# Three chunks' normalisation moved into the last chunk, and paced TensorE fillers

## The chip, the cores and the metric

One Trainium2 chip, one program on its 8 cores (two dies of four). Each core computes 128 of the 1024 output rows and reads the tokens before them. The time is the device time in microseconds (us) of the slowest core.

## The reference

`x` is (2, 512, 256). The result is two post-normalised layers:

```
x = layernorm(x + attention(x))
x = layernorm(x + feed_forward(x))

attention, for each of 16 heads (128 channels), tokens in order:
    err = S k_t - v_t
    S   = a_t * S - beta_t * err (x) k_t
    o_t = S q_t
    o   = (o - mean(o)) * rsqrt(var(o) + 1e-5) * ln_g + ln_b     # over the 128 channels of a head
    attention = (o * sigmoid(x Wg)) Wo

feed_forward:
    z = x W_syn + b_syn                   # 1024 columns
    threshold = the 102nd largest z of a row
    out = where(z >= threshold, relu(z), 0) W_out + b_out
    layernorm(x + out) * gamma + beta
```

W_syn and W_out are quantised to three values first.

## The kernel before

Three stages follow one another: `project`, `recur`, `finish`. `recur` walks over 512 tokens in 16 chunks of 32, each chunk in 8 leaves of 4 tokens (l = 0 to 7). Only the last four chunks give outputs; an output chunk is `oa[:, o]`, 128 channels by 512 columns (16 heads by 32 tokens).

All engines run a hand-written order; semaphores join them. In a leaf, TensorE (PE) adds old products (L856), waits for VectorE's (DVE) `p_first` (L1237), adds its product, then does `extras` (L970 and below: state updates L898, output products L904 and L862, and in the last chunk what is told below), and only then waits for DVE's `p_u` and issues the product of `p_u` that releases DVE's next `p_first`. So whatever PE does in `extras` stands ahead of the next leaf, and so does whatever DVE has in its own order between `p_u` and `p_first`.

Outputs are added up in `p_pq` in eight steps r = 0 to 7: DVE adds PE's product (L1234), GpSimd (POOL) multiplies by a decay (L1408), and so on. Steps 5 to 7 of the last chunk and the final scaling into `keep_oa` (L1344) come after its leaves (function `late`).

The normalisation of an output chunk c has these steps: `centre` (PE, L1585, one matmul over 512 columns), `squared` (ScalarE, ACT, L1604; then `gained`, L1600), `variances` (PE, L1595, 4 matmuls of one column each), square root (ACT, L1611 and L1702), reciprocal (DVE, L1616), `diagonal` (DVE, L1619), `scales` (PE, L1636, 4 matmuls of 128 columns), `scaled` (DVE, L1741), `gated` (DVE, L1746). An fp32 matmul shows as two instructions in the profile. Before the change, `centre` and `squared` of output chunks 0, 1, 2 lie in leaves 3, 4, 5 (ACT: 4, 5, 6) of the last chunk, their `variances` behind the last leaf, and everything else in `finish`. The tiles that the loads of `finish` overwrite become free after POOL's `p_pd` of the last chunk; SP then issues the loads, `p_norm` (the centring matrix) and `p_lngb` first, `p_gate` third.

After `Wo` (L1665) come the layer norm, z (L1678), the search for the threshold on DVE (13 rounds of an 8-largest and a replace on one half of the row's pairs, 7 on the other, L1792 and L1798), the hidden layer (L1810), its transposes (PE, L1686) and `W_out` (L1691). `keep_busy` (L1642) issues matmuls whose result nobody reads; 40 of them stand between z and the transposes.

Of the kernel before, what the change touches and what calls it, by code (L numbers as in the profile page):

```python
# [568 lines left out]
def recur(nc, ctx, sem, parts, ps, din, scratch, keep, norms, hooks, start, first_stored, store_rest, stored):  # L569
# [250 lines left out]
    def tensor(pe):  # L820
# [135 lines left out]
        def extras(c, l):  # L956
# [49 lines left out]
            if 0 <= c - GATE < GROUPS and l == 5:  # L1006
# [6 lines left out]
                mm.then_inc(sig["gate_mm"], 1)  # L1013
            if last and 3 <= l < 2 + OUT_CHUNKS:

                pe.wait_ge(sig["scaled_far"], c)
                pe.wait_ge(sig["ct_ev"], STEPS)
                pe.wait_ge(sig["gm"], STEPS)
                pe.wait_ge(sig["out"], o)
                norms["centre"](pe, l - 3)  # L1020
            if l == LEAVES - 1 and not last:
# [73 lines left out]
    def scalar(act):  # L1095
# [75 lines left out]
        for c in range(CHUNKS):  # L1171
            last = c + 1 == CHUNKS
            o = c - FIRST_OUT
            for l in range(LEAVES):
# [40 lines left out]
                if has_out(c) and l == 5:  # L1215
                    act.wait_ge(sig["bsq_mm"], 2 * o + 2)
                    copy(bs[:, :, :].rearrange("p q i -> p (q i)"), ps[:, B6, :]).then_inc(sig["bsq_ev"], 1)
                if last and 4 <= l < 3 + OUT_CHUNKS:
                    norms["squares"](act, l - 4)
                if has_out(c) and l == 6:  # L1220
# [9 lines left out]
    def vector(dve):  # L1230
# [121 lines left out]
        for c in range(CHUNKS):  # L1352
            o = c - FIRST_OUT
            for l in range(LEAVES):
# [176 lines left out]
def finish(nc, ctx, sem, parts, ps, din, scratch, out, keep, norms, tiles_free, values_free, start):  # L1531
# [4 lines left out]
    def sb(name, shape):  # L1536
# [31 lines left out]
    first = [(norm[:, :], din["norm"]), (lngb[:, :], din["lngb"])]  # L1568
    loads = [(gate[:, :, :], scratch["gate"]), (wo[:, :, :], din["woT"]), (xo[:, :], din["xo"]),
             (bsyn[:, :], din["bsyn"]), (wsyn[:, :, :].rearrange("p k n -> p (k n)"), scratch["ternary"][0]),  # L1570
             (wout[:, :, :].rearrange("p k n -> p (k n)"), scratch["ternary"][1]), (bout[:, :], din["bout"]),
             (gam[:, :], din["gam"].broadcast_to([P, HID])), (bet[:, :], din["bet"].broadcast_to([P, HID]))]
    NL = 16 * len(loads)
    sig = signals(sem, "p3_", "norm_in loaded cent_mm sq gained var_mm sd diag rs_mm scaled gated attn x1 xt_mm xt_ev z_mm zp z_ev zr_ev xb found y1 hid ht_mm ht_ev out_mm var root step res out")


    CENTRED, SCALES, VAR = (7, 4, 5, 2), (0, 1, 3, 6), 7
    SPARE = 4
    flat = lambda c: oa[:, c, :, :].rearrange("p h t -> p (h t)")
    squares = lambda c: sq[:, c, :] if c < EARLY else sq_last[:, :]  # L1580
# [25 lines left out]

    norms.update(centre=centre, read=centred_read, squares=squared)

    def root_first(act):
        act.wait_ge(sig["var_mm"], 1)  # L1610
        nc.scalar.activation(rs[:, 0:EARLY * BLOCKS], ps[:, VAR, 0:EARLY * BLOCKS], ACT.Sqrt, scale=1.0 / P, bias=eps).then_inc(sig["sd"], 1)  # L1611

    def diagonal(dve, tile, n, cols):
# [4 lines left out]
        k = cols.stop - cols.start  # L1618
        nc.vector.tensor_tensor(tile.rearrange("p (b i) -> p b i", i=P), ident[:, :].unsqueeze(1).broadcast_to([P, k, P]),  # L1619
                                     rs[:, cols].unsqueeze(2).broadcast_to([P, k, P]), ALU.mult).then_inc(sig["diag"], 1)  # L1620

    def sync(sp):
        tiles_free(sp)
        for dst, src in first:
            sp.dma_start(dst, src).then_inc(sig["norm_in"], 16)
        for dst, src in loads:
            sp.dma_start(dst, src).then_inc(sig["loaded"], 16)
        sp.wait_ge(sig["res"], 1)
        sp.dma_start(out, res[:, :]).then_inc(sig["out"], 16)
        sp.wait_ge(sig["out"], 16)  # L1630

    def tensor(pe):
        def scales(c):

            for b in range(BLOCKS):
                mm = nc.tensor.matmul(ps[:, SCALES[c], P * b:P * b + P], ones, squares(c)[:, P * b:P * b + P], start=True, stop=True)  # L1636
            mm.then_inc(sig["rs_mm"], 1)
# [85 lines left out]
    def vector(dve):  # L1723
# [11 lines left out]

        def scaled(c):
            dve.wait_ge(sig["rs_mm"], c + 1)
            dve.wait_ge(sig["gained"], c + 1)
            if c == 0:
                dve.wait_ge(sig["loaded"], NL)  # L1740
            tt(flat(c), flat(c), ps[:, SCALES[c], :], ALU.mult).then_inc(sig["scaled"], 1)  # L1741

        def gated(c):
            dve.wait_ge(sig["scaled"], c + 1)
            tokens = slice(CHUNK * c, CHUNK * c + CHUNK)
            stt(out=og[:, :, tokens], in0=oa[:, c, :, :], scalar=lngb[:, 1:2], in1=gate[:, :, tokens], op0=ALU.add, op1=ALU.mult).then_inc(sig["gated"], 1)  # L1746

        diagonal(dve, sq[:, :, :].rearrange("p c x -> p (c x)"), 0, slice(0, EARLY * BLOCKS))
        scaled(0)
        scaled(1)  # L1750
        gated(0)
        diagonal(dve, sq_last[:, :], 1, slice(EARLY * BLOCKS, OUT_CHUNKS * BLOCKS))
        steps = 2
        gated(1)
        scaled(2)
        scaled(3)
        gated(2)
        gated(3)

# [190 lines left out]
```

## Time and profile before

| | |
|---|---|
| Time, median of 3 runs | 692.28 us (692.15 to 706.71) |
| Profiled execution, its own time | 690.82 us |
| Its span, slowest core (core 2) | 688.8 us; the others 682.7 to 688.7 us |
| Mean granted clock of core 2 | 0.975 |
| PE, DVE, ACT, POOL busy | 89%, 74%, 43%, 56% of the span |
| Chain that ended last | PE 48%, issue 17%, POOL 15%, DVE 13% of the span |

Rows are from core 2 unless their group names another. Times are from the span's start. A timeline merges neighbouring instructions of one kind: start, time, engine, line, operation, output<-inputs, count, and in brackets the idle time before it with what ended it. PEclk is the clock granted to TensorE: 1.00 is 2.4 GHz, 0.50 is 1.2 GHz.

### The profile page before, as it was taken

How to read it: one execution, taken by the hardware profiler on the slowest of the kernel's cores; microseconds unless marked ns; L12 is line 12 of the kernel's file. 1: busy time of each engine (PE TensorE's matmuls, PEld its weight loads, DVE VectorE, ACT ScalarE, POOL GpSimd, SP SyncE). 2: the span in 40 equal slices, each digit the busy share in tenths (PEclk: the TensorE clock that was granted, in tenths of full speed). 3: DMA queues.
4: the chain of work that ended last, by engine and by line, in shares of the span. 5: the costliest groups of instructions: out<-in, count | busy, mean ns of one | idle time of the engine just before them, and what ended most of it. 6: DMA issues, size and time to landing. Idle time of an engine off the chain costs nothing.

```text
span 688.8 us, 16528 instructions; the slowest of 8 cores (682.7 to 688.8 us)
## 1 busy us (share of the span) xinstructions
PE 610.4 (89%) x5982; PEld 440.2 (64%) x5982; DVE 507.4 (74%) x1303; ACT 296.8 (43%) x906; POOL 389.1 (56%) x477
## 2 busy tenths in 40 slices
PE   5979898799989989999999898989998989999954
PEld 2444444567868667687786776757675757678643
DVE  3598999875757867768677787776869687743594
ACT  2886786755735344433434343333333324120101
POOL 8083946743737477685776866845574839440000
PEclk9999999989999999999999999999999999989986
DMA  8149787776175362463634523324040300450000
GB/s 254 44 112 316 206 278 236 202 220 216 37 205 145 124 215 85 147 166 109 217 109 124 177 70 123 115 71 169 2 169 2 143 33 13 140 199 1 0 0 9
DMA packets 50484, 89.64 MB, mean 130 GB/s; under 512 B 3922, under 2 KB 32083, under 8 KB 48100
## 3 DMA queue, kind: packets, MB, share of 16 engines
q1 hardware_dynamic: 50404, 88.58, 40.9%
q8 instruction: 49, 0.80, 0.5%
q14 instruction: 31, 0.25, 0.1%
HBM read 63.40 MB, written 24.84 MB: 128 GB/s over the span
## 4 chain that ended last, share of the span: by engine, by line
PE 48%; issue 17%; POOL 15%; DVE 13%; ACT 3%; DMA 2%; SPq 1%; POOLq 0%; DVEq 0%; ACTq 0%
PE ps L856 16%; DVE p_gp L1233 5%; PE ps L851 4%; PE ps L898 4%; PE ps L218 2%; PE ps L836 2%; POOL p_pr L405 2%; PE ps L862 2%; DVE p_top L1792 2%; DVE p_zw L1798 2%; PE ps L880 2%; PE ps L921 2%; POOL p_vr L395 2%; POOL p_wd L1408 2%; POOL p_pq L1408 2%
## 5 line engine op out<-in xcount | busy, mean ns | idle before, releaser
L1408 POOL TENSOR_TENSOR p_wd<-p_wd,p_rows 128x128 f32<-128x128 f32 (+2 forms) x95 | 107.5, 1132 | 85.1 <-DVE p_wd L1233 82.7
L856 PE MATMUL ps<-p_wd,p_gp 128*128 128x128 f32 x672 | 112.2, 288 | 0.0
L218 PE MATMUL ps<-p_xT,p_w 128*128 128x512 f32 (+1 forms) x256 | 96.4, 531 | 11.5 <-DMA p_w<-wpack 8.0
L1233 DVE TENSOR_TENSOR p_gp<-ps,keep_mn 128x256 f32<-128x256 f32 x224 | 101.7, 490 | 3.6 <-PE ps L851 3.6
L1096 ACT ACTIVATE p_rows<-ps 128x128 f32<-128x128 f32 (+1 forms) x128 | 39.5, 309 | 143.8 <-PE ps L836 143.1
L856 PEld LDWEIGHTS ps<-p_wd,p_gp 128*128 128x128 f32 x672 | 89.3, 192 | 14.7 <-issue 10.3
L305 DVE SCALAR_TENSOR_TENSOR p_y<-ps,p_cw,p_y 128x511 f32<-128x511 f32 (+2 forms) x144 | 79.4, 603 | 14.0 <-ACT p_y L248 13.7
L218 PEld LDWEIGHTS ps<-p_xT,p_w 128*128 128x128 f32 x256 | 46.7, 196 | 62.2 <-issue 54.3
L1237 DVE SCALAR_TENSOR_TENSOR p_u<-ps,keep_sc,p_ru 128x128 f32<-128x128 f32 x128 | 44.6, 349 | 42.8 <-PE ps L856 41.3
L1408 POOL TENSOR_TENSOR p_state<-p_state,p_decay 128x512 f32<-128x512 f32 x56 | 72.1, 1288 | 0.0
L1237 DVE SCALAR_TENSOR_TENSOR p_first<-ps,keep_sc,p_rows 128x128 f32<-128x128 f32 x128 | 45.5, 355 | 30.8 <-PE ps L856 24.0
L856 PE MATMUL ps<-p_first,p_gp 128*128 128x128 f32 x256 | 55.4, 298 | 11.3 <-DVE p_first L1237 9.6
L1408 POOL TENSOR_TENSOR p_ru<-p_rows 128x128 f32<-128x128 f32 x127 | 61.8, 490 | 0.9 <-ACT p_kt L1096 0.9
L1096 ACT ACTIVATE p_cols<-p_ke 128x128 f32<-128x128 f32 x128 | 55.8, 436 | 3.1 <-DMA p_vr<-scratch_vr 3.1
L836 PE MATMUL ps<-keep_ident,p_cols 128*128 128x128 f32 x280 | 53.8, 282 | 3.8 <-DMA p_vr<-scratch_vr 2.0
L856 PE MATMUL ps<-p_u,p_gp 128*128 128x128 f32 x224 | 50.4, 307 | 5.1 <-DVE p_u L1237 5.1
L856 PEld LDWEIGHTS ps<-p_first,p_gp 128*128 128x128 f32 x256 | 39.1, 193 | 21.3 <-issue 19.1
L1454 POOL TENSOR_TENSOR p_pd<-p_pd,p_vr 128x320 f32<-128x320 f32 x15 | 13.0, 865 | 69.0 <-DVE p_pd L1233 69.0
L851 PE MATMUL ps<-p_kk,p_ke 128*32 128x128 f32 (+7 forms) x1024 | 43.4, 241 | 9.1 <-DVE p_gq L1233 4.8
L856 PEld LDWEIGHTS ps<-p_u,p_gp 128*128 128x128 f32 x224 | 35.3, 195 | 18.5 <-DVE p_u L1237 9.8
L405 POOL TENSOR_TENSOR p_pr<-p_ke 128x256 f32<-128x256 f32 x15 | 17.7, 1181 | 50.1 <-ACT p_ke L264 50.1
L1233 DVE TENSOR_TENSOR p_wd<-p_u,p_rows 128x128 f32<-128x128 f32 x111 | 44.5, 401 | 0.0
(201 smaller groups left out, 1243.3 us busy)
## 6 DMA issues: line engine op xcount, KB each, us to landing
p_decay<-scratch_ac SPq DMA_DIRECT2D x14, 1024.0 KB, 5.4
p_w<-wpack SPq DMA_DIRECT2D x16, 512.0 KB, 11.2
p_ia<-scratch_ia SPq DMA_DIRECT2D x14, 512.0 KB, 4.1
p_ke<-scratch_ke SPq DMA_DIRECT2D x14, 512.0 KB, 4.9
p_rows<-scratch_al SPq DMA_DIRECT2D x104, 64.0 KB
scratch_ia<-p_ia SPq DMA_DIRECT2D x2, 2048.0 KB, 9.6
scratch_ke<-p_ke SPq DMA_DIRECT2D x2, 2048.0 KB, 12.0
scratch_ia<-p_ia SPq DMA_DIRECT2D x2, 1792.0 KB, 7.3
```

The costliest lines, as they stand in the source:

```text
L218: mm = nc.tensor.matmul(ps[:, BANK[u], 0:n], w[hg % 2][:, what, k, hh, :], xT[:, k, lo:S], start=(k == 0), stop=(k == KT - 1))
L305: ins = nc.vector.scalar_tensor_tensor(out=out, in0=old, scalar=cw[:, h, at + k:at + k + 1], in1=out, op0=ALU.mult, op1=ALU.add)
L395: mul = lambda o, a, b: nc.gpsimd.tensor_tensor(o, a, b, ALU.mult)
L405: nc.gpsimd.tensor_tensor(pr[h % 2][:, :].rearrange("p (m t) -> p m t", m=STEPS), ke[par][:, :, 0, 0:LEAF:PAIR, hh], ke[par][:, :, 0, 1:LE ...
L836: mm = nc.tensor.transpose(ps[:, CT, i * P:(i + 1) * P], cols[:, m % 2, i, :], ident[:, :])
L851: mm = nc.tensor.matmul(ps[32 * q:32 * q + 32, GB, P * i:P * i + HG * width[s]], leaf_rows(ke[par], q, s), side(q), start=True, stop=True)
L856: return nc.tensor.matmul(out, lhsT, rhs, start=False, stop=True, skip_group_check=True)
L898: mm = nc.tensor.matmul(ps[:, DP[j], P * i:P * i + P], kt[c % 2][rws, HG * half + i, :], ur[rws, HG * half + i, :], start=True, stop=True)
L1096: copy = lambda o, i: nc.scalar.activation(o, i, ACT.Copy)
L1233: mul = lambda o, a, b: nc.vector.tensor_tensor(o, a, b, ALU.mult)
L1237: scaled = lambda o, a, m, b: nc.vector.scalar_tensor_tensor(out=o, in0=a, scalar=sc[:, m:m + 1], in1=b, op0=ALU.mult, op1=ALU.mult)
L1408: mul = lambda o, a, b: nc.gpsimd.tensor_tensor(o, a, b, ALU.mult)
```

## The change

In the last chunk `centre` of chunks 0 to 2 moves one leaf earlier (leaves 2, 3, 4) and ACT's `squared` with it. Their `variances` go to PE's `extras` of leaf 5, the square roots to ACT's leaves 4 (a first one, which brings the table) and 5, the reciprocal to DVE's leaf 5. `diagonal`, which was one instruction over 1536 columns, becomes one of 512 for each chunk (leaf 5, leaf 6, and among the late steps); `scales` and `scaled` of chunk 0 go to leaf 6, `scales` of chunk 1 to PE's leaf 7; `scaled` of chunk 1 and `gated` of chunk 0 go between the late steps of the outputs. `scales` of chunk 2 stands behind the last leaf, the rest in `finish`. `p_gate` gets a semaphore of its own, and the wait for the other loads moves behind the last `gated`. The fillers ahead of the normalisation become fewer; the 40 after z become 3, and then 2 after every second step of the search and 2 after its end. POOL waits for DVE's `p_wd` of leaf 7 ahead of its last state product in three chunks.

```diff
@@ tensor, extras
-            if last and 3 <= l < 2 + OUT_CHUNKS:
+            if last and 2 <= l < 1 + OUT_CHUNKS:
                 ...
-                pe.wait_ge(sig["out"], o)
-                norms["centre"](pe, l - 3)
+                pe.wait_ge(sig["out"], l - 1)
+                norms["centre"](pe, l - 2)
+            if last and l == 5:
+                norms["variances"](pe)
+            if last and l >= 6:
+                norms["scales"](pe, l - 6)
@@ scalar
-                if last and 4 <= l < 3 + OUT_CHUNKS:
-                    norms["squares"](act, l - 4)
+                if last and 2 <= l < 1 + OUT_CHUNKS:
+                    norms["squares"](act, l - 2)
+                if last and l in (4, 5):
+                    norms["roots"](act, l - 4)
@@ vector
+                if c + 1 == CHUNKS and l == 5:
+                    norms["inverted"](dve)
+                    norms["diagonal"](dve, 0)
+                if c + 1 == CHUNKS and l == 6:
+                    norms["scaled"](dve, 0)
+                    norms["diagonal"](dve, 1)
...
-        for r in range(LATE, LEAVES):
-            late(CHUNKS - 1, r)
+        late(CHUNKS - 1, LATE)
+        norms["scaled"](dve, 1)
+        norms["diagonal"](dve, 2)
+        late(CHUNKS - 1, LATE + 1)
+        norms["gated"](dve, 0)
+        late(CHUNKS - 1, LATE + 2)
@@ gpsimd
+                if has_out(c) and l == LEAVES - 1 and not last:
+                    pool.wait_ge(sig["wn"], (LEAVES - 1) * c + LEAVES - 1)
@@ finish
-    CENTRED, SCALES, VAR = (7, 4, 5, 2), (0, 1, 3, 6), 7
+    CENTRED, SCALES, VAR, EARLY_VAR = (7, 4, 5, 2), (5, 4, 0, 6), 7, 4
+    FOUND = 2 * (ROUNDS_HI + ROUNDS_LO) - 2
+    def early_variances(pe):
+        pe.wait_ge(sig["sq"], EARLY)
+        pe.wait_ge(sig["gained"], EARLY)
+        variances(pe, range(EARLY))
+    def scales(pe, c):
+        pe.wait_ge(sig["diag"], c + 1)
+        ...
@@ finish, tensor
         values_free(pe)
-        pe.wait_ge(sig["sq"], EARLY)
-        variances(pe, range(EARLY))
-        keep_busy(4, SCALES[0])
+        scales(pe, 2)
         start(pe)
         centre(pe, EARLY)
-        pe.wait_ge(sig["diag"], 1)
-        for c in range(EARLY - 1):
-            scales(c)
-        pe.wait_ge(sig["sd"], 1)
         pe.wait_ge(sig["sq"], EARLY + 1)
         variances(pe, [EARLY])
-        scales(EARLY - 1)
-        pe.wait_ge(sig["diag"], 2)
-        scales(EARLY)
+        keep_busy(2)
+        scales(pe, EARLY)
         pe.wait_ge(sig["loaded"], NL)
-        keep_busy(5)
+        keep_busy(3)
         pe.wait_ge(sig["gated"], OUT_CHUNKS)
...
-        keep_busy(40, SCALES[0])
+        keep_busy(3, SCALES[0])
+        for n in range(1, FOUND, 2):
+            pe.wait_ge(sig["found"], n)
+            keep_busy(2, SCALES[0])
+        pe.wait_ge(sig["found"], FOUND)
+        keep_busy(2, SCALES[0])
@@ finish, vector
-        scaled(0); scaled(1); gated(0); diagonal(..., 1); gated(1); scaled(2); scaled(3); gated(2); gated(3)
+        gated(dve, 1)
+        scaled(dve, 2)
+        gated(dve, 2)
+        inverted(dve, 1, slice(EARLY * BLOCKS, OUT_CHUNKS * BLOCKS))
+        diagonal(dve, EARLY)
+        scaled(dve, EARLY)
+        gated(dve, EARLY)
+        dve.wait_ge(sig["loaded"], NL)
```

## Rows read from the trace of the kernel before

**Rows 1.** Chain of waits, last chunk to `Wo`: start, us, what ran.
```profile
618.22 3.62 PE ps L1642 x8
621.84 1.57 PE ps L1585 x2
...
627.45 1.16 PE ps L1636 x8
...
630.77 7.12 PE ps L1665 x32
```

**Rows 2.** Chain of waits, the end of the search and `W_out`.
```profile
666.91 0.70 DVE p_top L1792
667.64 0.76 DVE p_zw L1798 x2
...
675.21 1.97 PE ps L1686 x8
677.17 5.61 PE ps L1691 x16
```

**Rows 3.** Stretches: busy us of PE, weight loads, DVE, ACT, POOL; clock.
```profile
612.90:616.30 3.40, 2.79 (x24) 2.54 (x22) 1.30 (x4) 0.77 (x2) 1.99 (x6) 1.00 0.06 20
616.30:619.70 3.40, 3.40 (x14) 3.13 (x14) 3.00 (x8) 0.27 (x1) 0.09 (x1) 0.50 0.00 0
...
667.50:675.20 7.70, 0.00 (x0) 0.00 (x0) 7.29 (x18) 0.00 (x0) 0.00 (x0) 0.50 0.00 0
```

**Rows 4.** Waits after 595 us (total us, times, longest); DVE timeline, end of the outputs.
```profile
DVE p_pq L1234 <- POOL p_pq L1408: 1.1, 2, 0.6
...
617.48 1.05 DVE L1344 SCALAR_TENSOR_TENSOR keep_oa<-p_pq,keep_cio 128x128 f32<-128x128 f32 x4
```

**Rows 5.** Issues of DMAs: `p_lngb`, when, and us to landing (core 2; then core 1).
```profile
592.88 0.43 SPq L1625 DMA_DIRECT2D p_lngb<-lngb  x1
p_lngb<-lngb SPq DMA_DIRECT2D x1, 1.0 KB, 4.4
...
p_lngb<-lngb SPq DMA_DIRECT2D x1, 1.0 KB, 1.9
```

**Rows 6.** PE timeline: the product of `p_u` in leaf 2; a `centre`, the same in leaf 3.
```profile
596.04 0.49 PE L856 MATMUL ps<-p_u,p_gp 128*128 128x128 f32 x2
...
599.82 1.13 PE L1585 MATMUL ps<-keep_oa,p_norm 128*128 128x512 f32 x2
600.78 0.38 PE L856 MATMUL ps<-p_u,p_gp 128*128 128x128 f32 x2
```

**Rows 7.** DVE timeline: `p_first` of leaves 3 and 4.
```profile
597.01 0.33 DVE L1237 SCALAR_TENSOR_TENSOR p_first<-ps,keep_sc,p_rows 128x128 f32<-128x128 f32 x1
...
601.21 0.35 DVE L1237 SCALAR_TENSOR_TENSOR p_first<-ps,keep_sc,p_rows 128x128 f32<-128x128 f32 x1 [1.16 <-PE ps L856]
```

**Rows 8.** PE timeline of core 3: 24 `variances` at the full clock.
```profile
611.20 2.79 PE L1595 MATMUL ps<-p_norm,p_sq 128*128 128x1 f32 x24
```

**Rows 9.** ACT and DVE timelines: root, reciprocal, diagonal, `scaled`, `gated` of 512 columns.
```profile
618.25 0.27 ACT L1611 ACTIVATE p_rs<-ps,p_norm 128x12 f32<-128x12 f32 x1 [4.57 <-PE ps L1595]
...
618.63 0.23 DVE L1616 RECIPROCAL p_rs<-p_rs 128x12 f32<-128x12 f32 x1
625.84 0.75 DVE L1746 SCALAR_TENSOR_TENSOR p_og<-keep_oa,p_lngb,p_gate 128x512 f32<-128x512 f32 x1
626.70 0.69 DVE L1619 TENSOR_TENSOR p_sq_last<-keep_ident,p_rs 128x512 f32<-128x512 f32 x1
627.97 1.36 DVE L1741 TENSOR_TENSOR keep_oa<-keep_oa,ps 128x512 f32<-128x512 f32 x2
```

**Rows 10.** DVE's `p_wd` (two tiles of SBUF in): ns min/median/max.
```profile
L1233 DVE TENSOR_TENSOR p_wd<-p_u,p_rows x111: 273/282/1247, 139.7 to 609.0; 128x128 f32<-128x128 f32 x111
```

**Rows 11.** PE timeline: output products of steps 5 to 7; the 40 fillers.
```profile
613.79 0.95 PE L904 MATMUL ps<-p_gq,p_u 128*128 128x192 f32 x6 [0.61 <-DVE p_pq L1234]
...
646.26 17.43 PE L1642 MATMUL ps<-p_norm,keep_ident 128*128 128x256 f32 x80
```

More of the change, by code:

```diff
@@ L1568, in finish @@
     first = [(norm[:, :], din["norm"]), (lngb[:, :], din["lngb"])]
-    loads = [(gate[:, :, :], scratch["gate"]), (wo[:, :, :], din["woT"]), (xo[:, :], din["xo"]),
+    loads = [(wo[:, :, :], din["woT"]), (xo[:, :], din["xo"]),
              (bsyn[:, :], din["bsyn"]), (wsyn[:, :, :].rearrange("p k n -> p (k n)"), scratch["ternary"][0]),
@@ L1573, in finish @@
     NL = 16 * len(loads)
-    sig = signals(sem, "p3_", "norm_in loaded cent_mm sq gained var_mm sd diag rs_mm scaled gated attn x1 xt_mm xt_ev z_mm zp z_ev zr_ev xb found y1 hid ht_mm ht_ev out_mm var root step res out")
-    CENTRED, SCALES, VAR = (7, 4, 5, 2), (0, 1, 3, 6), 7
+    sig = signals(sem, "p3_", "norm_in gate_in loaded cent_mm sq gained var_mm sd diag rs_mm scaled gated attn x1 xt_mm xt_ev z_mm zp z_ev zr_ev xb found y1 hid ht_mm ht_ev out_mm var root step res out")
+    CENTRED, SCALES, VAR, EARLY_VAR = (7, 4, 5, 2), (5, 4, 0, 6), 7, 4
     SPARE = 4
+    FOUND = 2 * (ROUNDS_HI + ROUNDS_LO) - 2
     flat = lambda c: oa[:, c, :, :].rearrange("p h t -> p (h t)")
@@ L1594, in variances @@
                 i = BLOCKS * c + b
-                mm = nc.tensor.matmul(ps[:, VAR, i:i + 1], squares(c)[:, P * b:P * b + P], ones[:, 0:1], start=True, stop=True)
+                mm = nc.tensor.matmul(ps[:, VAR if c == EARLY else EARLY_VAR, i:i + 1], squares(c)[:, P * b:P * b + P], ones[:, 0:1], start=True, stop=True)
         mm.then_inc(sig["var_mm"], 1)
@@ L1605, in squared, with root_first, inverted @@
         gained(c)
-    norms.update(centre=centre, read=centred_read, squares=squared)
-    def root_first(act):
+    def early_variances(pe):
[4 more added lines that the diff above has]
+        pe.wait_ge(sig["diag"], c + 1)
+        for b in range(BLOCKS):
+            mm = nc.tensor.matmul(ps[:, SCALES[c], P * b:P * b + P], ones, squares(c)[:, P * b:P * b + P], start=True, stop=True)
+        mm.then_inc(sig["rs_mm"], 1)
+    def root_first(act, step):
+        if step == 0:
+            nc.scalar.activation(rs[:, OUT_CHUNKS * BLOCKS:], eps, ACT.Sqrt)
+            return
         act.wait_ge(sig["var_mm"], 1)
-        nc.scalar.activation(rs[:, 0:EARLY * BLOCKS], ps[:, VAR, 0:EARLY * BLOCKS], ACT.Sqrt, scale=1.0 / P, bias=eps).then_inc(sig["sd"], 1)
-    def diagonal(dve, tile, n, cols):
+        nc.scalar.activation(rs[:, 0:EARLY * BLOCKS], ps[:, EARLY_VAR, 0:EARLY * BLOCKS], ACT.Sqrt, scale=1.0 / P, bias=eps).then_inc(sig["sd"], 1)
+    def inverted(dve, n=0, cols=slice(0, EARLY * BLOCKS)):
         dve.wait_ge(sig["sd"], n + 1)
@@ L1617, in diagonal, with scaled, gated @@
         dve.wait_ge(sig["step"], n + 1)
-        k = cols.stop - cols.start
-        nc.vector.tensor_tensor(tile.rearrange("p (b i) -> p b i", i=P), ident[:, :].unsqueeze(1).broadcast_to([P, k, P]),
-                                     rs[:, cols].unsqueeze(2).broadcast_to([P, k, P]), ALU.mult).then_inc(sig["diag"], 1)
+    def diagonal(dve, c):
+        nc.vector.tensor_tensor(squares(c).rearrange("p (b i) -> p b i", i=P), ident[:, :].unsqueeze(1).broadcast_to([P, BLOCKS, P]),
+                                     rs[:, BLOCKS * c:BLOCKS * c + BLOCKS].unsqueeze(2).broadcast_to([P, BLOCKS, P]), ALU.mult).then_inc(sig["diag"], 1)
+    def scaled(dve, c):
+        dve.wait_ge(sig["rs_mm"], c + 1)
+        dve.wait_ge(sig["gained"], c + 1)
+        nc.vector.tensor_tensor(flat(c), flat(c), ps[:, SCALES[c], :], ALU.mult).then_inc(sig["scaled"], 1)
+    def gated(dve, c):
+        dve.wait_ge(sig["scaled"], c + 1)
+        if c == 0:
+            dve.wait_ge(sig["gate_in"], 16)
+            dve.wait_ge(sig["norm_in"], 32)
+        tokens = slice(CHUNK * c, CHUNK * c + CHUNK)
+        nc.vector.scalar_tensor_tensor(out=og[:, :, tokens], in0=oa[:, c, :, :], scalar=lngb[:, 1:2], in1=gate[:, :, tokens],
+                                            op0=ALU.add, op1=ALU.mult).then_inc(sig["gated"], 1)
+    norms.update(centre=centre, read=centred_read, squares=squared, variances=early_variances, scales=scales, roots=root_first,
+                 inverted=inverted, diagonal=diagonal, scaled=scaled, gated=gated)
     def sync(sp):
@@ L1625, in sync @@
             sp.dma_start(dst, src).then_inc(sig["norm_in"], 16)
+        sp.dma_start(gate[:, :, :], scratch["gate"]).then_inc(sig["gate_in"], 16)
         for dst, src in loads:
@@ L1632, in tensor @@
     def tensor(pe):
[L1633 to L1637, printed above, removed]
         def keep_busy(n, bank=SPARE):
@@ L1644, in tensor @@
         values_free(pe)
-        pe.wait_ge(sig["sq"], EARLY)
-        variances(pe, range(EARLY))
-        keep_busy(4, SCALES[0])
+        scales(pe, 2)
         start(pe)
         centre(pe, EARLY)
-        pe.wait_ge(sig["diag"], 1)
-        for c in range(EARLY - 1):
-            scales(c)
-        pe.wait_ge(sig["sd"], 1)
         pe.wait_ge(sig["sq"], EARLY + 1)
         variances(pe, [EARLY])
-        scales(EARLY - 1)
-        pe.wait_ge(sig["diag"], 2)
-        scales(EARLY)
+        keep_busy(2)
+        scales(pe, EARLY)
         pe.wait_ge(sig["loaded"], NL)
-        pe.wait_ge(sig["gained"], EARLY)
-        keep_busy(5)
+        keep_busy(3)
         pe.wait_ge(sig["gated"], OUT_CHUNKS)
@@ L1694, in scalar @@
     def scalar(act):
-        act.wait_ge(sig["norm_in"], 32)
-        nc.scalar.activation(rs[:, OUT_CHUNKS * BLOCKS:], eps, ACT.Sqrt)
-        root_first(act)
         squared(act, EARLY)
@@ L1733, in link @@
             dve.wait_ge(sig["step"], steps)
[L1736 to L1752, printed above, removed]
-        steps = 2
[L1754 to L1758, printed above, removed]
+        gated(dve, 1)
+        scaled(dve, 2)
+        gated(dve, 2)
+        inverted(dve, 1, slice(EARLY * BLOCKS, OUT_CHUNKS * BLOCKS))
+        steps = 2
+        diagonal(dve, EARLY)
+        scaled(dve, EARLY)
+        gated(dve, EARLY)
+        dve.wait_ge(sig["loaded"], NL)
         def statistics(src, k):
```

## The prediction

> **What bounds the kernel now.** I read the spans and clocks of the cores first (core 2 is the slowest, so its rows carry the sum), then the chain of waits from the last chunk on, then the timelines of PE, DVE and ACT for the same stretch, and last the clock by stretches. The chain shows that nothing of the stretch is spare: in leaves 3 to 6 of the last chunk it runs over PE, because PE's `extras` stand ahead of the product that releases DVE. After the last output is scaled (617.48 + 1.05 = 618.5 us) it needs 12.2 us until `Wo` starts at 630.8 [rows 1, 4]. In these 12.2 us the reader should see fillers and `centre` at half speed: 8 filler instructions take 3.62 us there and 80 take 17.43 us later, 1.74 for 8 [rows 1, 11]. The stretches say why: the granted clock is 1.00 until 616.3 and 0.50 from there on [rows 3], after PE had waited 0.61 us and then issued products of one column [rows 8, 11]. The second place is the search. It is DVE alone, nothing in the change shortens it. But the 80 filler instructions are over at 663.7 [rows 11], and the clock of 667.5 to 675.2 is 0.50 [rows 3], so transposes and `W_out` begin at half clock: 1.97 + 5.61 us [rows 2].
>
> **A. What is added ahead of the end of the outputs.** All of this was behind the last leaf or beside it, and now stands in queues on the chain.
>
> - Leaf 2: `centre` takes 0.96 us of PE (599.82 to the next product at 600.78 [rows 6]). DVE's `p_first` follows such a product by 0.43 (600.78 to 601.21 [rows 6, 7]); that of leaf 2 is at 596.04, and `p_first` came at 597.01 only, since DVE was busy, so 0.54 is spare: +0.4. But PE now asks for the constants early. On core 2 `p_lngb` landed at 592.88 + 4.4 = 597.3, where PE is free at 596.0; on core 1 it took 1.9 [rows 5]. Bounds +0.4 and +1.7; I take 1.7, as the slowest core counts and this is its row. The same two `centre` in leaves 3 and 4 cost nothing new.
> - Leaf 5: 24 products of one column, 2.79 us at full clock on core 3 [rows 8], in place of a `centre`: +1.8.
> - Leaf 5 on DVE: root 0.27, reciprocal 0.23, a diagonal of 512 columns 0.69 [rows 9], with two handoffs of 0.1 some 1.4 us from PE's last product to `p_first`, where 0.43 was enough: +1.0. All of DVE's leaf 6, and PE behind it, waits for this.
> - Leaf 6: `scales`, 8 instructions, 1.16 [rows 1], about 1.1 until PE goes on: +1.1. Then `scaled` and a diagonal on DVE; two operations of this size in a row take 1.36 [rows 9]. With a handoff of 0.1 and less the 0.43: +1.0.
> - Leaf 7: `scales` of chunk 1, 1.16, of which 0.61 fits in PE's present wait [rows 1, 11]: +0.5.
> - Late steps: `scaled`, diagonal and `gated` are 1.36 + 0.75 = 2.1 us of DVE [rows 9]. DVE waits 1.1 us for POOL there [rows 4]: +1.0.
> - DVE beside POOL: `p_wd`, which reads two tiles of SBUF, takes 0.27 to 1.25 us [rows 10]. A diagonal and a `gated` are of this kind and come while POOL still works: 0 to 1.0 each, no gain possible; I take 0.25 each, nearer the median of 0.28 than the longest: +0.5.
> - ACT: the square root's table came behind the last leaf and now comes in leaf 4; ACT has nothing due until PE's leaf 5 is over. 0. PE's waits on semaphores of the search: 0, see C.
> - POOL's new wait for `p_wd`: two multiplications of that leaf stand ahead of it in POOL's queue, and DVE issues the `p_wd` at the leaf's beginning. I take 0; without this cover it is one long `p_wd`, 1.25, in each of three chunks. SP's queue keeps its order, the own semaphore of `p_gate` moves nothing: 0; `gated` needs `p_gate` over 15 us after its issue.
>
> These make +8.6. **The clock** comes on top. Leaf 5 now ends with 2.8 us of one-column products and then over 1 us in which PE waits for ACT and DVE, more of the same than what stood ahead of the fall at 616.3. So I expect the fall at the end of leaf 5. What it costs: not below 0, since half clock speeds nothing up; the stretch from 616.3 lasted until about 623 [rows 1, 3], 6.8 us, and in a stretch where PE sets the pace half of it is lost, 3.4. Leaf 6 is full of PE work, which should bring the clock back sooner: I take a stretch of half that length, +1.7. A is **+10.3**.
>
> A rule speaks for the term on POOL: the Trainium skill, page "SBUF — State Buffer", section "Who interferes with whom", says that a DVE instruction with two SBUF inputs and a GpSimd instruction that reads SBUF use one interface, and "Issue order, not op shape, decides who blocks." The spread of `p_wd` agrees. By it `gated`, issued first, would hold up POOL's last multiplication instead, and the term would stay at some 0.5.
>
> **B. What is left after the outputs.** Before, 12.2 us. After, at full clock: `centre` 1.13, a square on ACT (512 columns, as DVE's 0.7), 8 variances 0.93 (a third of 2.79), root 0.27, reciprocal 0.23, diagonal 0.69, `scales` 1.16, `scaled` 0.68, `gated` 0.75 [rows 1, 6, 8, 9], sum 6.5, with handoffs 6.9. The other two `gated` and one `scaled` lie beside `centre` and the square on DVE. At half clock `centre` is 1.57 [rows 1], the two fillers ahead of `scales` 1.8 instead of 0.9, `scales` twice as long: about 9.4. PE has only one `scales` between the late products and `centre`, so part of it will be at half clock: I take 8.3. B is **-3.9**, bounds -5.3 and -2.8.
>
> **C. The end of the search.** Two steps take 0.70 + 0.76 us [rows 2], two fillers 0.87 (17.43 / 40 each [rows 11]): PE pauses 0.6 us at a time, no longer than the pauses of the last chunk, in which the clock stayed at 1.00. So I expect 1.00 at the transposes. `W_out` has 16 instructions of the form of which 32 take 7.12 us in `Wo` [rows 1]: 3.6 instead of 5.6; the eight transposes save 0.4 once ACT's copy between them is counted, which the clock doesn't change. C is **-2.4**; 0 if the clock falls all the same. The two last fillers are done 0.9 us after the search, while DVE still makes the threshold and the first half of the hidden layer, 1.4 us: 0, at most +0.1.
>
> **Sum**: 10.3 - 3.9 - 2.4 = +4.0 us. On the profiled execution, 690.82, this gives 694.8; the median of the runs is 1.5 above it, so **696.3**.
>
> **Rivals.**
> 1. *The clock holds through the chunk and the constants are early*: A is 10.3 - 1.7 - 1.3 = 7.3, B -5.3, C -2.4: -0.4, 691.9. For it: leaf 6's products are dense, and constants are early on core 1; against it, the row that fell after less. Chance 0.2.
> 2. *Slower, by the clock at one place*: PE between the variances of leaf 5 and `Wo`. If leaves 6 and 7, broken by DVE's added work, don't bring the clock back, a second stretch of 1.7 is paid in A, B is 9.4 instead of 8.3, and `Wo` starts at half clock, where 2 us of its 7.12 cost 1 more: +3.8, 700.1. It decides where PE's first product of leaf 7 is issued: clock 0.50 there, and this is the case. For it: PE's work per leaf stays as it was while the leaves become longer. Chance 0.2.
> 3. *The paced fillers don't do what they are for*, the clock falls during the search as before: C is 0, 698.7. Against it, the pauses of the last chunk. Chance 0.07.
> 4. *The added work is mostly beside something*: rival 1, and DVE's terms (1.0, 1.0, 1.0) vanish in its idle time: 688.9. DVE does wait for PE once in each leaf; but its new work sits behind PE's end, not ahead of it. Chance 0.13.
>
> Forecast 0.4. **Range**: 689.5 to 700.5 takes in the forecast with its bounds and rivals 1 to 3; rival 4 and what of rival 2 goes further, 0.2 together, stay out. A measurement of this kernel tells about 2% (13.8 us) from no change; no case reaches this. Adding every upper bound (A with 1.5 more for POOL and 3.75 for its new wait) to rival 2 gives 705. Faster 0.01, same 0.96, slower 0.03.
>
> **What would show it.** In the trace after: `p_first` of leaf 6 about 1.4 us behind the last variance, and of leaf 7 as far behind `scales`; the end of `keep_oa` at about 629 (618.5 + 10.3); from there to `Wo` 7 to 9.4 us; clock 0.50 in the last leaves, 1.00 from the search on; `W_out` near 3.6 us. I am wrong if `keep_oa` ends before 625 (the chunk hid the work), if the clock of leaves 6 and 7 is 1.00 throughout, or if the transposes start at half clock.

## The result, and the profile after

The changed kernel takes 699.48 us (median of 4 runs, 698.95 to 707.13) where the kernel before took 692.21 on the same chip: a ratio of **1.0104, 95% interval 1.0081 to 1.0127**. It is about 1% slower, within the 2% named above and inside the range, 3.2 us above the forecast of 696.3.

In some executions of either kernel, a few cores ran for a long stretch at a granted clock of 0.81, and the ratio can't always leave these out; so beside each ratio I give the *mean of the cores*: the mean span of all cores, over all executions, whose mean granted clock was at least 0.964. For the kernel before it is 687.4 to 687.8 us on each of four chips; the scatter of a run's executions leaves a difference to it open by 0.4 to 0.7 us, so differences of 1 us can be read, smaller ones not. By this measure the change costs +5.4 us (692.7, from the run e9 below).

The profiled execution took 698.95 us; its slowest core is core 2 again (the others 688.9 to 696.7 us). Its span and mean granted clock, and its busy times:

```profile
core 2: 697.2 us, clock 0.972
```

```profile
PE 619.5 (89%) x5980; PEld 442.2 (63%) x5980; DVE 508.4 (73%) x1305; ACT 296.9 (43%) x906; POOL 390.0 (56%) x477
```

The span of core 2 grew by 8.3 us. Four pieces make that up. The first product `p_first` of leaf 2 of the last chunk starts at 596.33, before 593.75: +2.58, made by two longer stretches at half clock near 140 and 205 us, which cores of the kernel before have too (core 4 has one of 10.2 us at 135.6); it isn't the change. From there to the end of the outputs (the end of the last scaling into `keep_oa`, 630.82) it is 34.49 us, before 24.77: **+9.72** (A). From there to `Wo` 10.39, before 12.19: **-1.80** (B). `Wo` and the search are equal (43.7 both). From the search's end, where the hidden layer starts, to the last residual 6.25, before 8.40: **-2.15** (C). The sum is +8.35, within 0.05 of the span's growth.

The chain of waits of core 2 in this stretch (start, us, what ran), which answers to [rows 1, 2]:

```profile
595.44 4.23 DMA p_lngb<-lngb
...
611.56 3.29 PE ps L1614 x24
...
620.77 0.91 PE ps L1635 x8
622.30 0.88 DVE p_sq L1653
624.48 0.89 PE ps L1635 x8
...
630.87 2.09 PE ps L1604 x2
...
633.63 1.86 PE ps L1614 x8
635.50 1.92 PE ps L1688 x4
637.41 1.71 PE ps L1635 x8
639.12 2.26 PE ps L1688 x6
641.38 6.92 PE ps L1702 x32
...
683.47 1.99 PE ps L1688 x8
...
687.36 3.73 PE ps L1733 x16
```

The load of 1 KB (`p_lngb`), the 24 `variances` (L1614), two `scales` (L1635) and DVE's diagonal (L1653) are now links of the chain. Behind the outputs (630.87 on), `centre`, `variances`, fillers (L1688) and `scales` take about twice what they take at full clock. `W_out` is 3.73 us, before 5.61.

The stretches of core 2 (busy us of PE, weight loads, DVE, ACT, POOL; clock, DMA share, GB/s), which answer to [rows 3]:

```profile
613.60:620.40 6.80, 6.80 (x29) 6.03 (x29) 2.00 (x6) 0.27 (x1) 0.00 (x0) 0.50 0.15 54
620.40:630.70 10.30, 5.12 (x39) 4.61 (x37) 6.98 (x17) 0.60 (x1) 4.25 (x8) 1.00 0.00 0
630.70:640.90 10.20, 9.34 (x27) 7.04 (x28) 4.53 (x8) 1.44 (x3) 0.00 (x0) 0.50 0.00 0
640.90:691.00 50.10, 44.84 (x170) 29.06 (x169) 30.84 (x70) 3.94 (x8) 0.00 (x0) 1.00 0.00 1
```

The clock fell twice, on this core as on the other seven: here while PE streamed the 24 single columns of leaf 5, and again at 630.7, after leaves in which PE was busy for only 5.12 of 10.3 us. All but the last 0.3 us of B lies in the second fall. From 640.9 on, through the search, it is 1.00, where it was 0.50 before from 667.5.

PE's timeline (idle time before, and what ended it, in brackets), which answers to [rows 6, 8, 11]:

```profile
599.80 1.10 PE L1604 MATMUL ps<-keep_oa,p_norm 128*128 128x512 f32 x2 [1.11 <-DMA p_lngb<-lngb]
...
611.49 3.36 PE L1614 MATMUL ps<-p_norm,p_sq 128*128 128x1 f32 x24
...
623.59 0.46 PE L856 MATMUL ps<-p_first,p_gp 128*128 128x128 f32 x2 [1.70 <-DVE p_first L1243]
...
627.83 1.13 PE L1635 MATMUL ps<-p_sq,p_norm 128*128 128x128 f32 x8 [1.74 <-DVE p_sq L1653]
630.87 2.07 PE L1604 MATMUL ps<-keep_oa,p_norm 128*128 128x512 f32 x2 [1.91 <-DVE keep_oa L1350]
```

PE waits four times: for the constants, for DVE in leaf 7, for the third diagonal, for the last output. Before, its longest waits in this part were 0.61 and 0.54 us.

DVE's and POOL's timeline between leaf 5 and the end of the outputs, which answers to [rows 4, 7, 9]:

```profile
615.19 0.23 DVE L1648 RECIPROCAL p_rs<-p_rs 128x12 f32<-128x12 f32 x1 [3.61 <-ACT p_rs L1643]
615.45 0.69 DVE L1653 TENSOR_TENSOR p_sq<-keep_ident,p_rs 128x512 f32<-128x512 f32 x1
616.06 0.34 DVE L1243 SCALAR_TENSOR_TENSOR p_first<-ps,keep_sc,p_rows 128x128 f32<-128x128 f32 x1
...
621.70 0.69 DVE L1659 TENSOR_TENSOR keep_oa<-keep_oa,ps 128x512 f32<-128x512 f32 x1 [1.08 <-PE ps L1635]
622.30 0.88 DVE L1653 TENSOR_TENSOR p_sq<-keep_ident,p_rs 128x512 f32<-128x512 f32 x1
623.10 0.34 DVE L1243 SCALAR_TENSOR_TENSOR p_first<-ps,keep_sc,p_rows 128x128 f32<-128x128 f32 x1
...
627.80 0.75 DVE L1667 SCALAR_TENSOR_TENSOR p_og<-keep_oa,p_lngb,p_gate 128x512 f32<-128x512 f32 x1
...
627.96 0.74 POOL L1424 TENSOR_TENSOR p_pq<-p_pq,keep_al 128x64 f32<-128x64 f32 x1 [0.99 <-DVE p_pq L1240]
628.81 0.22 DVE L1240 TENSOR_TENSOR p_pq<-p_pq,ps 128x64 f32<-128x64 f32 x1 [0.26 <-POOL p_pq L1424]
```

Nothing stands between DVE's diagonal and `p_first`: the added work is added length. `p_first` of leaf 6 starts 1.2 us behind the last variance (614.85), that of leaf 7 1.4 us behind the `scales` of leaf 6 (621.68).

### The profile page after: what moved, and what is told of

It reads as the page before. It is cut to its first block, busy times and chain, and to the rows that moved or that the text cites. A ratio compares the mean times of both kernels' runs of the same rounds, so it can differ in the third digit from the quotient of the medians.

```text
span 697.2 us, 16527 instructions; the slowest of 8 cores (688.9 to 697.2 us)
## 1 busy us (share of the span) xinstructions
PE 619.5 (89%) x5980; PEld 442.2 (63%) x5980; DVE 508.4 (73%) x1305; ACT 296.9 (43%) x906; POOL 390.0 (56%) x477
## 4 chain that ended last, share of the span: by engine, by line
PE 48%; issue 17%; POOL 15%; DVE 13%; ACT 3%; DMA 3%; SPq 1%; POOLq 0%; DVEq 0%; ACTq 0%
PE ps L856 17%; DVE p_gp L1239 5%; PE ps L851 4%; PE ps L898 4%; PE ps L218 2%; POOL p_pr L405 2%; PE ps L862 2%; PE ps L836 2%; DVE p_zw L1823 2%; PE ps L880 2%; DVE p_top L1817 2%; PE ps L921 2%; POOL p_vr L395 2%; POOL p_pq L1424 2%; PE ps L867 2%
## 5 line engine op out<-in xcount | busy, mean ns | idle before, releaser
L856 PE MATMUL ps<-p_wd,p_gp 128*128 128x128 f32 x672 | 114.3, 292 | 0.0
L856 PEld LDWEIGHTS ps<-p_wd,p_gp 128*128 128x128 f32 x672 | 91.4, 196 | 14.6 <-issue 10.1
L856 PE MATMUL ps<-p_first,p_gp 128*128 128x128 f32 x256 | 56.0, 301 | 12.1 <-DVE p_first L1243 10.3
L851 PE MATMUL ps<-p_kk,p_ke 128*32 128x128 f32 (+7 forms) x1024 | 43.7, 242 | 9.2 <-DVE p_gq L1239 4.8
```

The source lines that it names most:

```text
L851: mm = nc.tensor.matmul(ps[32 * q:32 * q + 32, GB, P * i:P * i + HG * width[s]], leaf_rows(ke[par], q, s), side(q), start=True, stop=True)
L856: return nc.tensor.matmul(out, lhsT, rhs, start=False, stop=True, skip_group_check=True)
```

## The experiments

(In the expectations, the end of the outputs is taken 0.12 us earlier than here, so their stretches from there to `Wo` are longer by as much.)

Theory: the moved work stands on the chain in the last chunk and costs more there than it saves behind it, half clock and late constants come on top, and the paced fillers are a gain by themselves. The rivals are told with each run. "Chunk" below is A, from `p_first` of leaf 2 to the end of the outputs.

**e1: the paced fillers alone.** In the kernel before:

```
-        keep_busy(40, SCALES[0])
+        keep_busy(3, SCALES[0])
+        for n in range(1, FOUND, 2):
+            pe.wait_ge(sig["found"], n)
+            keep_busy(2, SCALES[0])
+        pe.wait_ge(sig["found"], FOUND)
+        keep_busy(2, SCALES[0])
```

> The kernel before with the paced fillers alone, normalisation as it was. Theory (the two parts are independent, the fillers keep the clock through the search): hidden layer to the sum behind W_out 6.25 us as in the changed kernel instead of 8.4, so about 2.1 us faster, 690.1. Rival (the gain at the end of the search depends on what ran before it, or PE's fillers slow DVE's search): 692 or slower, search longer than 43.7 us.

Ratio 0.9964 (0.9938 to 0.999); mean of the cores -2.0 us. From the end of the search to the last residual 6.25 us on all cores. The granted clock of the slowest core, `Wo` to the end, by stretches:

```profile
626.10:687.40 61.30, 52.06 (x220) 35.29 (x218) 39.85 (x90) 5.97 (x13) 0.00 (x0) 1.00 0.00 1
```

This half of the change is a gain, and the search is no longer than before (43.7 us): the rival is out. The run shows something else: three cores (3, 6 and 7) had no fall of the clock behind the chunk, and there the outputs' end to `Wo` took 9.68 us, against 12.19 with a fall of 6.8 us. Core 7, its last scaling, its start of `Wo` and the stretch between them:

```profile
613.25 1.06 DVE L1344 SCALAR_TENSOR_TENSOR keep_oa<-p_pq,keep_cio 128x128 f32<-128x128 f32 x4
...
623.99 1.35 PE L1666 MATMUL ps<-p_wo,p_og 128*128 128x256 f32 x5
```

```profile
613.30:624.00 10.70, 9.65 (x61) 7.89 (x59) 9.08 (x16) 1.60 (x4) 0.00 (x0) 1.00 0.00 0
```

So of the 12.2 us from which the prediction subtracted, 2.5 were half clock.

**e2: the moved normalisation alone**, the changed kernel with its 40 fillers back in one piece.

> The changed kernel with the 40 fillers after z again, normalisation in the last chunk kept. Theory: the whole loss comes from the normalisation, so 2.1 us more than the changed kernel, about 701.6, with the clock at 0.50 at the transposes. Rival (the paced fillers cost something elsewhere, the third clock level of 0.81 on two cores for one): equal to the changed kernel, 699.5, or less.

Ratio 1.0102 (1.0064 to 1.014); mean of the cores +7.15 us, and the clock at the transposes is 0.50 again on all eight cores. With e1's -2.0 this makes +5.2, the whole change +5.4: the two halves add up.

**e3: the clock held in the chunk**, the changed kernel with more fillers:

```
+            if last and l in (5, 6): hold(pe, l - 3)      # 2 and 3 fillers behind the product of p_u
...
+        keep_busy(3, 0)
         scales(pe, 2)
+        keep_busy(4, 1)
         start(pe)
```

> The changed kernel with fillers in PE's waits: 2 behind leaf 5, 3 behind leaf 6, 3 and 4 on either side of the scales of chunk 2. They fit in waits of 1.1, 1.7, 1.7 and 1.9 us, so they cost under 0.3 us themselves. If half clock is the larger part of the loss: leaves 6 and 7 at 1.00, outputs' end 3 us earlier, outputs to Wo about 7 instead of 9 to 10.5, together 4 to 5 us, 695. If the loss is the work standing on the chain: the part behind the outputs gains 2 to 3, leaves 5 to 7 stay within 1 us, 697. If the clock falls all the same: 699.5.

Ratio 1.0019 (0.9994 to 1.0043); mean of the cores +2.5 us, 2.9 less than the change. Behind the chunk the clock is 1.00 on six cores, and the chain of core 3 there reads:

```profile
624.00 1.14 PE ps L1606 x2
625.16 0.61 ACT p_sq_last L1625
625.81 1.07 PE ps L1616 x8
...
628.15 1.17 PE ps L1637 x8
629.35 0.70 DVE keep_oa L1661
630.07 0.76 DVE p_og L1669
630.88 7.19 PE ps L1710 x32
```

6.94 us from the end of the outputs (623.94) to `Wo`. Leaf 5 stays at 6.83 us; leaf 6 is 5.19 us on the two cores without a fall in the chunk, 6.65 on the others. Taking a core without any fall and without the wait for constants, A is 30.98 us (core 5: 626.78 - 594.60, less 1.2 for its late constants): +6.2 to before is work on the chain. What this work buys is 9.68 - 6.94 = 2.74. So both parts of the theory hold: the move loses by itself, and the clock adds to it.

**e4: fillers out**, the changed kernel without the fillers ahead of work that was ready:

```
-        keep_busy(2)
         scales(pe, EARLY)
-        keep_busy(3)
...
-        pe.wait_ge(sig["found"], FOUND)
-        keep_busy(2, SCALES[0])
```

> The changed kernel without the five fillers between the last variances and Wo and without the pair behind the end of the search. Theory (these fillers stand ahead of work that is ready: scales started 0.7 us after its diagonal, Wo 0.6 after its gate, the transposes 0.4 after the hidden layer): 1.3 us less between the outputs and Wo and 0.4 less at the end, 697.8. Rival (without them the clock stays at half longer, and Wo pays it): Wo takes 9 us instead of 7.1, 700 or more.

Ratio 1.0078 (1.0054 to 1.0102); mean of the cores +7.1, 1.7 worse than the change. Core 2's clock and `Wo`:

```profile
622.20:635.90 13.70, 8.84 (x25) 6.36 (x26) 5.54 (x12) 1.44 (x3) 0.00 (x0) 0.50 0.00 0
```

```profile
633.07 8.54 PE ps L1700 x32
```

The outputs' end to `Wo` is 8.8 to 9.7 us on the eight cores, hardly shorter than the change's 8.9 to 10.4, and the clock came back only after 13.7 to 17.1 us, so that `Wo` took 8.54 us instead of 6.92, and `Wo` to the search's end 45.1 to 46.8 instead of 43.7. The rival was right: these fillers delay work that is ready and pay for it. Only the last pair was in the way: the search's end took 5.91 us, 0.34 less.

**e5: constants early**, the changed kernel with `norm` and `lngb` in tiles of their own, loaded at the start.

> The changed kernel with the centring matrix and the gain and bias columns in tiles of their own, loaded with the masks at the start, so that nothing of the last chunk waits for them. Theory (the late constants are a cost of their own on the chain): the step from the first product of leaf 2 to that of leaf 3 becomes 3.68 us on every core, where the slowest core had 4.83; with the clock's falls as they are the median falls by about 1.2 us to 698.3, a ratio of about 1.0085 to the kernel before. Rival (PE's wait there only takes the place of a wait that comes anyway, or the clock takes the gain back): 699.5, ratio 1.010 or more.

Ratio 1.0024 (1.0 to 1.0048); mean of the cores +3.9. PE's timeline of core 3, one of the two that reach leaf 2 last, the same `centre`, now without a wait:

```profile
598.90 1.12 PE L1605 MATMUL ps<-keep_oa,keep_norm 128*128 128x512 f32 x2
```

Leaf 2 is 3.68 us on every core, as expected. The gain of 1.5 us in the mean of the cores is more than the 0.5 that this gives there (four of eight waited in the profiled run of the change, for 0.4 to 1.5 us): the falls of the clock in the chunk were also shorter in this run (3.4 us on all cores; 6.8 on seven of eight in the change). Whether the first shortened the second isn't shown; run e9, the unchanged kernel, also had 3.4 on seven cores.

**e6: DVE's new work behind `p_u`.**

```
                 scaled(u ...)                       # DVE's p_u
+                if last and l == 6: inverted; diagonal 0; diagonal 1
+                if last and l == 7: scaled 0
...
-                if last and l == 5: inverted; diagonal 0
-                if last and l == 6: scaled 0; diagonal 1
```

> The changed kernel with VectorE's new work (reciprocal and both diagonals of the early scales, and the scaling of the first outputs) moved behind its last product of a leaf, so that none of it stands ahead of the first product of the next leaf. Theory (work standing on the chain: PE's and VectorE's added work add up): leaf 5 to 6 falls by about 1.0 us from 6.83 to 5.8 and leaf 6 to 7 by about 1.0 us; in all some 2 us less, 697.5, ratio about 1.0075. Rival (PE's added products alone set the length of a leaf, VectorE's work lies beside them, or the clock falls one stretch earlier and takes it back): no change, 699.5.

Ratio 1.0026 (1.0 to 1.0051); mean of the cores +3.4, 1.9 less than the change. DVE's timeline of core 2 of this run:

```profile
607.37 0.35 DVE L1243 SCALAR_TENSOR_TENSOR p_first<-ps,keep_sc,p_rows 128x128 f32<-128x128 f32 x1 [3.12 <-PE ps L856]
...
608.72 0.22 DVE L1648 RECIPROCAL p_rs<-p_rs 128x12 f32<-128x12 f32 x1
608.97 1.29 DVE L1653 TENSOR_TENSOR p_sq<-keep_ident,p_rs 128x512 f32<-128x512 f32 x2
...
613.01 0.35 DVE L1243 SCALAR_TENSOR_TENSOR p_first<-ps,keep_sc,p_rows 128x128 f32<-128x128 f32 x1 [1.29 <-PE ps L856]
```

The reciprocal and both diagonals now lie in time that DVE spends waiting for PE, of which 1.29 us are still left ahead of the next `p_first`. Leaf 5 is 5.98 to 6.2 us on six cores. So the place of this work in DVE's queue, not its amount, cost nearly 2 us, though leaf 7 with the outputs grows from 7.7 to 8.1 us.

**e7 and e10: the kernel before with its clock held.** Both with the paced fillers but for their last pair. e7:

```
             (4 variances of chunk c)
+            if c < EARLY - 1: hold(pe, 1, 0)
...
-        keep_busy(4, SCALES[0])
+        keep_busy(2, SCALES[0])
...
+        norms["hold"](pe, 1, 0)
         pe.wait_ge(sig["pqadd"], LEAVES * (OUT_CHUNKS - 1) + LATE)
```

e10 was meant to be denser between the variances, "behind every four". A chunk has just four of them, so this is where e7 has its fillers already: two in all, not five. What e10 changes is one filler less behind the variances and one more ahead of the last outputs:

```
-        keep_busy(2, SCALES[0])
+        keep_busy(1, SCALES[0])
...
-        norms["hold"](pe, 1, 0)
+        norms["hold"](pe, 2, 0)
```

> The kernel before, its normalisation behind the chunk as it was, with the paced fillers but for their last pair, and with PE kept from standing or streaming single columns alone behind the chunk: one filler product before the output products of the last chunk, one behind the variances of each of the first chunks, and two instead of four behind the last variances. Theory (half clock behind the chunk cost the kernel before about 2.5 us): the clock stays at 1.00 between the end of the chunk and Wo, the stretch from the end of the outputs to Wo is 9.8 us where it was 12.3, and the search's end takes 5.9 us; together with the paced fillers some 5 us less than before, 688.5, ratio about 0.993. Rival (the clock falls all the same, or the fillers only delay the variances): the paced fillers' gain alone, 691.3, ratio 0.9965, or worse.

> The kernel before with the paced fillers but for their last pair, and with a filler product behind every four single-column products (five in all instead of two), two ahead of the last output products and one behind the variances. Theory (single-column products let the clock fall, and denser fillers hold it): the clock stays at 1.00 to Wo on at least six cores, 9.9 us from the end of the outputs to Wo, some 2 us less in the mean of the cores than with the sparser fillers, ratio about 0.991. Rival (the fillers only delay the first centring product, or the clock falls all the same): the same time or more, ratio 0.9946 or above.

e7: ratio **0.9946** (0.9916 to 0.9976), mean of the cores -2.4. The clock still fell on five of eight cores, and with the last pair's 0.34 this is e1 again: the rival. e10: mean of the cores -2.8, ratio 0.9968 (0.9929 to 1.0006). Stretches of core 2 of e7, then of core 2 of e10:

```profile
615.70:619.10 3.40, 3.40 (x10) 2.05 (x9) 1.99 (x2) 0.44 (x1) 0.00 (x0) 0.50 0.00 0
619.10:626.20 7.10, 6.63 (x48) 5.89 (x47) 6.08 (x10) 1.00 (x3) 0.00 (x0) 1.00 0.00 0
```

```profile
616.10:619.50 3.40, 3.40 (x28) 3.30 (x28) 2.26 (x8) 0.00 (x0) 0.70 (x2) 1.00 0.00 0
619.50:622.90 3.40, 2.40 (x12) 1.35 (x12) 2.25 (x4) 1.45 (x3) 0.00 (x0) 1.00 0.00 0
```

In e10 the clock is 1.00, and it is 9.76 us to `Wo`, on six of eight cores, as the theory said; in e7 on three. But this can't be the density between the single-column products, which is the same; if it is the edit, it is the second filler in PE's wait ahead of the last outputs. It made leaf 7 with the outputs 7.0 us long instead of 6.7, and a fall had cost 0.8 us or 2.5, not 2.5 always. So the gain on e7 is 0.3 us, within the scatter, where 2 were expected, and whether single columns beside denser fillers keep the clock wasn't tried.

**e8: the changed kernel mended**: e5, e6, the paced fillers without the last pair and e3's fillers with one behind each of leaves 5 and 6.

> The changed kernel with four edits together: the constants loaded at the start, VectorE's new work behind its last product of a leaf, one filler product behind the early variances of leaf 5 and one behind the early scales of leaf 6, three before and four behind the last scales, and the paced fillers without their last pair. Theory (the change costs what stands on the chain in the last chunk, and half clock; both can be mended in part): clock at 1.00 behind the chunk, 7.0 us from the end of the outputs to Wo, the last chunk from leaf 2 on some 4 us shorter than in the changed kernel, in all 8 to 10 us less than the changed kernel, 689 to 691, ratio 0.995 to 0.998. Rival (the added products of PE alone set the chunk's length): about the changed kernel with the clock held, 696, ratio 1.002.

Ratio 0.9974 (0.9949 to 0.9999); mean of the cores -0.2. On core 4, whose clock stayed at 1.00 throughout, A is 29.53 us and from there to `Wo` 6.94:

```profile
606.90:632.00 25.10, 23.16 (x160) 18.54 (x158) 14.56 (x33) 5.34 (x10) 6.89 (x12) 1.00 0.25 101
```

That is +4.8 and -2.74 against a kernel before at full clock. Even with these four edits the move loses 2 us, which the paced fillers just pay for. The total, 693.7, missed the 689 to 691 that I expected: six of eight cores still had a fall of 3.4 us in leaves 5 and 6.

**e9: the changed kernel again**, with more executions.

> The changed kernel unchanged, timed against the kernel before on one chip with more executions. Mean over the eight cores' spans is the measure beside the slowest core. Theory (the two parts add up): the normalisation alone cost 7.3 us in the mean of the cores and the paced fillers alone gave 2.0 back, so 5.3 us in the mean of the cores, and 5 to 6 us on the slowest, ratio 1.007 to 1.008. Rival (the first timing holds: the parts do not add up on the slowest core): 7 us, ratio 1.0104.

Mean of the cores +5.4, as the theory said (5.3). The ratio on the slowest core, 1.0111 (1.0058 to 1.0165), holds both expectations and doesn't decide between them.

**e11: e10 with four instead of five fillers ahead of `Wo`.**

> The kernel before with the paced fillers but for their last pair, the denser fillers behind the single-column products, and four instead of five fillers ahead of Wo. In the last run of this kernel with five, the time was that of two cores which ran at a granted clock of 0.81 for 30 us near 150 us, long before the change. Theory (held clock and paced fillers are worth what the undisturbed cores show): 9.8 us from the end of the outputs to Wo on at least six cores, 43.7 for the search, 5.9 for its end; some 3 us less than the kernel before in the mean of the cores, ratio 0.992 to 0.995. Rival (the slowest core is made elsewhere, by what the clock does before the last chunk): ratio 0.997 or more.

Mean of the cores -2.7; the clock didn't fall on five of eight cores, and there the outputs' end to `Wo` is still 9.76 us, so the filler taken out had delayed nothing. The ratio, 1.0048 (1.0002 to 1.0094), says nothing of the edit: in the profiled execution cores 2, 3, 6 and 7 ran at 0.81 for most of the time from 47 to 206 us, long before the last chunk, as this row of core 2 shows. So the rival took place: the slowest core was made where the two kernels don't differ.

```profile
150.80:205.60 54.80, 52.93 (x568) 42.41 (x570) 32.46 (x96) 31.29 (x120) 26.88 (x39) 0.81 0.40 117
```

The lowest ratio is that of e7 (0.9946), the kernel before with paced fillers but for their last pair; by the mean of the cores e7, e10 and e11 (-2.4 to -2.8) can't be told apart.

## Why the prediction was right, and where it was not

The sign and the reason were right: the normalisation stands on the chain of the last chunk, and what it frees behind the chunk and at the search's end is less. None of the prediction's three signs of being wrong appeared: `keep_oa` ended at 630.8, leaf 6 began at half clock, and the transposes ran at full clock. By its steps, on core 2:

| Step | predicted | measured |
|---|---|---|
| A, leaf 2: `centre`, late constants | +1.7 | +1.6 (3.26 to 4.83) |
| A, leaf 5: variances, DVE | +2.8 | +3.2 (4.16 to 7.35), +2.7 at full clock |
| A, leaf 6: scales, DVE, with the clock's 1.7 | +3.8 | +4.0 (3.09 to 7.04) |
| A, leaf 7 and outputs | +2.0 | +1.0 (6.73 to 7.71) |
| **A** | **+10.3** | **+9.7** |
| **B** | **-3.9** (-5.3 to -2.8) | **-1.8** |
| **C** | **-2.4** | **-2.15** |
| Sum | +4.0 | +5.8 |

On core 2 A came out near, but partly by luck: over the eight cores it is +7.6 to +10.3 (mean +9.1) in this execution and +7.0 to +9.7 (mean +7.9) in e9, since the constants came late on some cores only and the falls of the clock differ.

**B is the step that failed**, outside its own bounds: what is left after the outputs was put at 8.3 us and measured 10.4. The prediction took a stretch at mostly full clock off 12.2 us, 2.5 of which were half clock already (e1); and its worst case, 9.4 us, priced only `centre`, two fillers and `scales` at half clock. The clock was 0.50 until 640.9, so the 8 variances took 1.86 and not 0.93, and the fillers stood ahead of ready work: the last diagonal was ready at 636.73 and `scales` began at 637.2, the last `gated` was done at 640.63 and `Wo` began at 641.2. The 9.4 was passed on three of the eight cores, and on all eight in e9 (9.9 to 10.5). The sum for full clock was good: 6.9 predicted, 6.94 measured in e3. What was mis-sized is how long the clock stays low: the prediction expected one stretch of 3.4 us in leaf 6 and a part of B, and there were two, of 6.8 and 10.2 us.

**Rival 2** named a second stretch at half clock and gave 700.1, close to the result. Its marker is absent: at PE's first product of leaf 7 (623.59) the clock was 1.00, and so it was on the other cores. The second stretch came later, from a new fall at 630.7, not from a clock that failed to come back, and `Wo` started at full clock. Its amount was near, its mechanism was not what happened.

**The clock in A** (+1.7, bounds 0 and 3.4): e3's cores without a fall have 5.19 us in leaf 6, the changed kernel 6.6 to 7.8, and in e9 5.9 to 7.2, so 0.7 to 2.6. **Leaf 7** was mis-sized the other way, +1.0 for +2.0; which of its three terms (`scales`, the late DVE work, POOL) shrank isn't shown.

**POOL.** DVE issued `gated` at 627.80 and POOL its last multiplication at 627.96; the latter took 0.74 us, before 0.30, and DVE then waited 0.26. Here the measurement goes with the rule of the Trainium skill, page "SBUF — State Buffer", section "Who interferes with whom": the one issued first keeps going. POOL's new wait for `p_wd` cost nothing: the chunks 12 to 14 (from `p_first` to `p_first`) take 35.1, 36.5 and 36.4 us, before 35.0, 36.6 and 36.5.

**C.** `W_out` was 3.73 us where 3.6 was expected. The last filler pair was put at 0 to 0.1: PE worked on it and on the bias until 686.0, when the half of the hidden layer had been ready for 0.4 us; e4 measures the pair at 0.34.

The other difference of the total, +2.6 us ahead of leaf 2, is in no step: which core is slowest is decided in part by stretches at half clock at 135 and 205 us, which differ from core to core in both kernels. In the mean of the cores the change is +5.4, nearer the +4.0 of the sum than the +7.3 on the slowest core.

## What to carry to other kernels

Work that waits behind a loop is not free to move into it because its engine shows idle time there: ask whose queue it will stand ahead of. Here 6.2 us of chain were paid for 2.74 behind the loop. A likely reason, which no run isolates, is that behind the loop a part of this work lay beside other work: before, from 616.3 to 623.1, PE was busy for all of the 6.8 us and DVE for 3.95. Placing DVE's part behind the product that PE waits for took nearly 2 us of that back. And before subtracting from a stretch, find out at which clock it ran: a part of the gain may be clock that the new order loses again.

## What the runs showed of the hardware

- A PE that the profile shows as busy without a gap can lose its clock: it fell to 1.2 GHz during the 24 matmuls of one column in leaf 5 (613.6 on core 2), in a chunk full of work. It need not: three cores of e1 issued 24 such matmuls behind the loop in 2.79 us and stayed at 2.4 GHz. Between the two lies something that these runs don't show.
- The same load of 1 KB landed after 4.2 us on one core and 1.9 us on another of the same execution:

```profile
p_lngb<-lngb SPq DMA_DIRECT2D x1, 1.0 KB, 4.2
...
p_lngb<-lngb SPq DMA_DIRECT2D x1, 1.0 KB, 1.9
```

  (core 2, then core 1 of the changed kernel). Core 2 issued it at 595.4 of its own span, core 1 at 590.7; but in e1 the two cores with the latest issue, at 596.2, had it after 1.8 and 1.9 us. So what makes it slow isn't shown.
- Between the two levels there is a granted clock of 0.81. On core 7 of the changed kernel it held from 642.3 to 694.4, and from the start of `Wo` to the search's end it took 45.65 us instead of 43.7:

```profile
642.30:694.40 52.10, 46.08 (x147) 28.55 (x145) 34.03 (x80) 4.57 (x10) 0.00 (x0) 0.81 0.00 0
```

  The Trainium skill, page "TensorE: Matmul & The Clock Gate", Part 1, tells of a limiter that takes a whole die to 13/16 of the clock once three of its cores run dense matmuls. The level agrees (0.81). The cores don't: here it came on two cores of a die (6 and 7) while 4 and 5, with the same work, stayed at 1.00.
